# FFN activation in scalar-and-tensor form, and the statistics of later batches one block at a time

**Profiler page.** The page is one execution under the profiler, slowest core; times in us unless marked ns, Lnnn a source line. Parts: engine busy times, 40 slices in busy tenths (PEclk is TensorE's granted clock), DMA queues, the critical chain, the costliest instruction groups (busy, mean ns, idle before and its releaser), DMA issues.

```text
span 1180.8 us, 27065 instructions
## 1 busy us (share of the span) xinstructions
PE 1137.7 (96%) x7456; PEld 1015.9 (86%) x7456; DVE 1014.6 (86%) x2814; ACT 939.7 (80%) x3398; POOL 742.9 (63%) x938
## 2 busy tenths in 40 slices
PE   5689999999999999999999999999999999999997
PEld 4578898898888899999888899999988888988886
DVE  5899988878999977787899997888789999899984
ACT  5677888878888878977888887887788887788873
POOL 5788877767776645654666664665566665665641
PEclk9899999999999999999999999999999999999999
DMA  3763534534232142443322142243322212212111
GB/s 114 227 215 104 173 127 140 193 112 144 95 106 93 63 152 68 147 137 108 109 73 99 32 139 81 90 157 104 126 73 79 93 63 99 90 64 72 42 39 36
DMA packets 79361, 126.27 MB, mean 107 GB/s; under 512 B 5840, under 2 KB 49872, under 8 KB 74352
## 3 DMA queue, kind: packets, MB, share of 16 engines
q1 hardware_dynamic: 78176, 122.31, 31.8%
q10 hardware_dynamic: 816, 1.57, 0.4%
q0 software_dynamic: 224, 0.66, 0.2%
HBM read 87.82 MB, written 36.70 MB: 105 GB/s over the span
## 4 chain that ended last, share of the span: by engine, by line
PE 72%; DVE 18%; issue 5%; ACT 2%; DMA 1%; SPq 0%; DVEq 0%; POOL 0%; ACTq 0%
PE bank_t L677 9%; PE bank_q L546 5%; PE bank_o L548 5%; PE bank_o L546 5%; PE bank_o L547 5%; PE bank_q L548 5%; PE bank_q L547 5%; PE bank_s L546 4%; PE bank_s L548 4%; PE bank_s L547 4%; PE bank_y L714 4%; PE bank_y L716 4%; PE bank_y L715 4%; DVE probs L880 3%; PE bank_q L635 3%
## 5 line engine op out<-in xcount | busy, mean ns | idle before, releaser
L1456 POOL TENSOR_SCALAR probs<-probs,inv_sum 128x256 f32<-128x256 f32 (+3 forms) x512 | 288.0, 572 | 225.5 <-DVE inv_sum L889 225.5
L880 DVE CUSTOM_DVE_ANT_0 probs<-bank_s,maskf,q_scale 128x256 f32<-128x256 f32 (+3 forms) x512 | 277.2, 542 | 29.9 <-PE bank_s L659 28.9
L896 DVE TENSOR_TENSOR pT_lo<-bank_t,pT_hi 128x384 fp32r<-128x384 f32 (+2 forms) x512 | 231.1, 452 | 73.4 <-ACT pT_hi L1253 73.2
L1238 ACT ACTIVATE probs<-probs,exp_bias 128x256 f32<-128x256 f32 (+3 forms) x512 | 284.2, 559 | 5.9 <-DVE exp_bias L880 4.1
L1253 ACT ACTIVATE pT_hi<-bank_t 128x384 fp32r<-128x384 f32 (+2 forms) x512 | 208.7, 408 | 57.1 <-PE bank_t L677 57.0
L677 PE MATMUL bank_t<-idf,probs 128*128 128x128 f32 x1280 | 223.8, 273 | 4.2 <-POOL probs L1456 2.5
L1439 POOL TENSOR_TENSOR rope_a<-rope_a,rope_b 128x512 f32<-128x512 f32 x128 | 165.0, 1289 | 51.9 <-DVE rope_b L815 51.6
L1426 POOL TENSOR_TENSOR q_scale<-q_meansq,neg_half 128x4 f32<-128x4 f32 x128 | 131.3, 1026 | 65.2 <-DVE q_meansq L845 64.1
L714 PE MATMUL bank_y<-wo_sb,oT_hi 128*128 128x256 f32 x512 | 158.7, 310 | 4.0 <-DVE oT_lo L903 3.7
L677 PEld LDWEIGHTS bank_t<-idf,probs 128*128 128x128 f32 x1280 | 154.7, 141 | 7.4 <-issue 3.5
L546 PE MATMUL bank_s<-kt_ring,q_hi 128*128 128x256 f32 (+2 forms) x384 | 150.8, 393 | 1.2 <-DVE exp_bias L880 0.7
(11 more groups left out here) (212 smaller groups left out, 2918.8 us busy)
## 6 DMA issues: line engine op xcount, KB each, us to landing
wq_sb<-wq_split SPq DMA_DIRECT2D x24, 1024.0 KB, 5.2
wo_sb<-wo_split SPq DMA_DIRECT2D x96, 256.0 KB, 2.7
wq_split<-wq_sb SPq DMA_DIRECT2D x8, 1024.0 KB, 5.7
wo_split<-wo_sb SPq DMA_DIRECT2D x32, 256.0 KB, 2.2
kt_ring<-kt_split SPq DMA_DIRECT2D x15, 512.0 KB, 3.4
wkv<-wkv_split SPq DMA_DIRECT2D x6, 1024.0 KB, 5.7
v_cur<-v_split SPq DMA_DIRECT2D x15, 384.0 KB, 2.9
wo_raw<-in_wo SPq DMA_DIRECT2D x32, 128.0 KB, 2.4
```

The lines of the kernel that those rows point to most:

```text
L880: dve.tensor_tensor_reduce(probs[:, r, tri(i)], bank_s[i % 2][:, 0:w], maskf[:, S - w:S], scale=q_scale[:, q % 2, i, n % 4:n % 4 + 1], sca ...
L896: dve.tensor_tensor(p_blocks(pT_lo, r, i, w), bank_t[i % 2][:, 0:w * P].rearrange("p (j t) -> p j t", t=P), p_blocks(pT_hi, r, i, w).bitca ...
L1238: act.activation(p, p, ACT.Exp, bias=exp_bias[:, n % 2, i:i + 1], scale=-1.0, accum_out=row_sum[:, n % 2, i:i + 1]).then_inc(exp_done[i], 1)
L1456: pool.tensor_scalar(p, p, inv_sum[:, n % 2, i:i + 1], 1.0, ALU.mult, ALU.mult).then_inc(probs_ready[i], 1)
```

**Old kernel.**

- time, median of 3 runs: 1183.39 us (1181.66 to 1183.73)
- profiled execution: 1182.57 us, span 1180.8 us
- PE busy: 1137.7 us (96%)
- DVE busy: 1014.6 us (86%)
- ACT busy: 939.7 us (80%)
- POOL busy: 742.9 us (63%)
- chain that ended last, by engine: PE 72%, DVE 18%, issue 5%, ACT 2%, DMA 1%
- from one L973 to the next in FFN steps: 308.30 to 325.50 us: 17.2 us for two steps

**Reference program.**

```python
xn = _layernorm(x, axis=-1)
x = x + attn(xn) + ffn(xn)
# attn: q = rms_norm(xn @ Wq), k = rms_norm(xn @ Wk), v = xn @ Wv, rope(q, k),
#       causal softmax(q k^T / sqrt(128)) @ v, @ Wo
# ffn, operands of every product rounded to fp8 e4m3:
ff_gate = _qdot(x, w_gating[0])
ff1 = _qdot(x, w_gating[1])
activations = gelu(ff_gate) * ff1
outputs = _qdot(activations, w_linear)
```

**Modification.** Three of the six instructions of the activation take the form with two tensors and a scalar (`scalar_tensor_tensor`): the two that had two tensors get a multiplication by 1.0 ahead of their operation, and the bitwise and with a constant gets the same tensor as a second operand, and-ed again. The statistics of batches 1 to 3 are split: block 0 runs three steps ahead of the one that held all four, and one further block in each of the three steps that follow (`t + 7`, `t + 6`, `t + 5`, `t + 4`). Blocks 0 and 2 stand after `masked_min(t, 2)`, 1 and 3 where all four stood.

```diff
+            def ln_block(b, j):
+                if b == 0:
+                    dve.wait_ge(x0_in[j], 16)
+                else:
+                    dve.wait_ge(x_in[b % YR], 16 * (b // YR + (1 if b % YR else 0)))
+                return dve.bn_stats(bn[:, j], y_sb[:, b % YR, j])
+
             def ln_statistics(b):
                 for j in range(NB):
-                    if b == 0:
-                        dve.wait_ge(x0_in[j], 16)
-                    elif j == 0:
-                        dve.wait_ge(x_in[b % YR], 16 * (b // YR + (1 if b % YR else 0)))
-                    i = dve.bn_stats(bn[:, j], y_sb[:, b % YR, j])
+                    i = ln_block(b, j)
                 i.then_inc(ln_chain, 1)
...
-                    dve.tensor_tensor(act_b[:], act_b[:], up_b[:, n % 2], ALU.mult).then_inc(act_prod, 1)
+                    dve.scalar_tensor_tensor(act_b[:], act_b[:], 1.0, up_b[:, n % 2], ALU.mult, ALU.mult).then_inc(act_prod, 1)
...
-                    dve.tensor_scalar(act_magic[:].bitcast(U16), act_b[:].bitcast(U16), 0x7F80, None, ALU.bitwise_and).then_inc(act_exp, 1)
+                    dve.scalar_tensor_tensor(act_magic[:].bitcast(U16), act_b[:].bitcast(U16), 0x7F80, act_b[:].bitcast(U16), ALU.bitwise_and,
+                                             ALU.bitwise_and).then_inc(act_exp, 1)
...
-                    dve.tensor_tensor(act8[:, hc], act_b[:], act_magic[:], ALU.subtract).then_inc(act_done, 1)
+                    dve.scalar_tensor_tensor(act8[:, hc], act_b[:], 1.0, act_magic[:], ALU.mult, ALU.subtract).then_inc(act_done, 1)
...
+            def ln_block_at(t, j):
+                b = batch_at(t, "L", 0)
+                if b:
+                    i = ln_block(b, j)
+                    if j == NB - 1:
+                        i.then_inc(ln_chain, 1)
...
                 masked_min(t, 3)
-                layernorm(t + 4, 0)
+                ln_block_at(t + 6, 1)
+                ln_block_at(t + 4, 3)
                 act_first_at(t - 3, 2)
...
                 masked_min(t, 2)
+                ln_block_at(t + 7, 0)
+                ln_block_at(t + 5, 2)
                 pT_low(t - 1, 1)
```

**Forecast.** The prediction took TensorE as the floor in the FFN steps, its idle time capping the gain. It counted 5 us for the activation and 0.5 us for the statistics: 1183.4 - 5.5 = 1178 us, between 1172.5 and 1182.5.

**Outcome.** New time over old: 1.0157, so slower.

The kernel with the change took 1201.6 us (median of 4 runs, 1200.79 to 1201.88) against 1182.8 us before (4 runs): a ratio of 1.0157, 95% interval 1.0145 to 1.0169. It is 18.8 us slower.

A forecast was written before the change was run, and what follows sets the result against it.

The forecast's parts named there:

- the price of the form: In the activation, three VectorE instructions of 939, 850 and 845 ns would take 680, saving 594 ns a chunk, 19.0 us.
- VectorE and TensorE are nearly balanced in the FFN steps: In the first FFN stretch, VectorE is busy for 124.58 of 130 us and TensorE, the floor, for 128.00.
- capped by TensorE's idle time: In the FFN steps, TensorE idles 2.71 in 250 us, so about 6 us can be had; 5 us counted.
- The way to a slower end: Activation form costs 950 ns on 16-bit operands, 216 ns more a chunk: about 1188 us; slower by over 0.2%, chance 0.11.
- the statistics are nearly free: Moving three of four 415 ns blocks from one step, for three batches, shifts 3.7 us of VectorE; 0.5 us gain counted.

**Why the prediction was wrong.**

**The main cause.** The change is 18.8 us slower (1201.6 against 1182.8 us, ratio 1.0157) because the scalar-and-tensor form needs some 680 ns for the 128x512 16-bit elements for which the two-tensor form needed 416 and the tensor-and-constant form 280 (the shortest of 32 in the traces), and because VectorE sets the pace where two of the three instructions stand. A chunk of 128 hidden features takes two steps of the main loop. The multiplication and the bitwise and stand in the first, ahead of the instruction (into `q_lo`) that TensorE's query projection waits for, and that wait grew from 6.4 to 19.9 us; the subtraction stands in the second, which has room. With the bitwise and alone in the new form the kernel took 10.2 us more, with the multiplication alone 6.8 us, with the subtraction alone 1.0 us, which is within the noise.

**The step that failed: the price of the form.** The prediction compared the means of the old instructions (bitwise and 939, multiplication 850, subtraction 845 ns) with the 680 ns of another instruction of the activation that already had the new form, and counted 594 ns saved for a chunk. The two prices were not alike. The means hold a wait, of about 410 to 790 ns from the shortest to the median, until GpSimd's running instruction ends; the 680 ns hold none, as that instruction shows 671 to 689 ns wherever it was timed. The new form waits just as long (the bitwise and 788 ns before and 812 after, from its shortest to its median), and its work on top is longer: 955 ns more for a chunk, 30.6 us in all, instead of 19.0 us less. The spread of durations in the trace before, 280 to 1098 ns for one instruction of one shape, was the sign.

The Trainium skill, "VectorE: DVE Perf Modes", section "The perf-mode tier table", puts `tensor_tensor` on bf16 data in SBUF at twice and `tensor_scalar` at four times the plain rate. The traces agree, for the bitwise and on uint16 too: after the end of GpSimd's instruction the old multiplication needed 0.27 us and the old bitwise and 0.15 us, and both need 0.55 us in the new form.

**Right: VectorE and TensorE are nearly balanced in the FFN steps.** The prediction said that a gain would be capped by TensorE's idle time, which no run tests; a loss had no such cap. The multiplication, the bitwise and and the scaling behind them grew by 681 ns in the first step of a chunk, and 18.8 / 32 = 588 ns of it reached the time. An extra statistics instruction of 487 ns behind the scaling, with the activation unchanged, cost 10.9 us. What counts seems to be the time ahead of `q_lo`: in the kernel after, the chunk that begins at 342.50 us has one statistics block of 0.42 us behind `q_lo` in its first step and another in its second, and the next chunk begins 17.84 us later, against 17.82 us for the chunk before.

**The way to a slower end: in part luck.** The prediction named a form that costs more on 16-bit operands than on f32, at 950 ns and 1188 us. The direction came out, the mechanism did not: at its shortest the form took 680 and 683 ns on 16-bit operands, as with the f32 operand, and the means of 1112 to 1358 ns are this work with the wait on top.

**Right in the time, wrong in its ground: the statistics are nearly free.** The prediction counted 0.5 us of gain, because the steps that held the four blocks carry no activation. With the statistics alone spread over four steps the kernel took 1182.33 us against 1183.21, ratio 0.9995 (0.9986 to 1.0005). But in the kernel before the blocks of batches 2 and 3 do stand between activation instructions, in the second step of a chunk:

```profile
366.49 0.86 DVE L987 TENSOR_TENSOR act<-act_b,act_magic 128x512 bf16<-128x512 bf16 x1
...
368.85 1.40 DVE L772 BATCH_NORM_STATS2 bn<-y_sb 128x6 f32<-128x256 f32 x4
...
371.30 0.68 DVE L966 SCALAR_TENSOR_TENSOR act_b<-gate_t,gate_b 128x512 bf16<-128x512 f32 x1
```

That their move changed nothing fits the room of that step, where the 8.5 us that the subtraction's new form added cost 1.0 us.

**What the longer hold on GpSimd adds.** With extra statistics instructions (341, 492 and 341 ns, of which some 70 ns each overlap with the next instruction) behind the three, and the activation as before, the kernel took only 6.4 us more, since the waits for GpSimd in the bitwise and and in the scaling shrank by 435 ns together. In the new form they did not shrink: the longer instruction delays GpSimd by the same time, whose normalisation went from 0.76 to 1.02 us and whose subtraction from 0.79 to 1.19, and the next wait is as long as ever. TensorE itself waits no longer for GpSimd's normalised softmax rows (2.5 us in all before, 2.4 after). So the hold is not the cost by itself, but it keeps the cost from being taken up. That the two engines hold each other up is read from when their instructions end; no run took GpSimd's work away.

**What to carry to other kernels.**

Before an instruction's mean is compared with another's, look at the shortest and the longest of its kind: a spread of 280 to 1098 ns for one shape can mean, as it did here, that a wait for another engine is in it, and a new form that works longer then keeps the wait and adds its work. A slower form is paid almost in full where its engine paces the step (here 588 of 681 ns for a chunk), and hardly at all one step later (1.0 of 8.5 us). Time added to an engine can also vanish into waits that it already had, so a pad that is to price an engine's time belongs behind the last such wait.

**What the runs showed of the hardware.**

That the activation's multiplication and bitwise and on VectorE last until GpSimd's running 128x512 instruction ends, and then for their own 0.15 to 0.55 us, was not expected, nor that GpSimd's next one is then held in turn. The statistics over a constant tile, with one tensor read, showed no such wait: 341 ns for 185 columns and 492 ns for 330, while GpSimd was at work on its tiles.

The Trainium skill, "SBUF — State Buffer", section "SBUF: two separate sides", describes this as a lock on a shared port pair that one of the two engines holds for its whole instruction while the other blocks. The traces agree for GpSimd's work on 128x512 tiles (449 to 812 ns of waiting). They differ for its power of 128x4 elements, recorded as 1.02 us long. The timeline of the kernel after, one such meeting:

```profile
337.19 1.02 POOL L1440 TENSOR_TENSOR q_scale<-q_meansq,neg_half 128x4 f32<-128x4 f32 x1
...
337.88 0.68 DVE L969 SCALAR_TENSOR_TENSOR act_b<-gate_t,gate_b 128x512 bf16<-128x512 f32 x1
```

VectorE's instruction starts 0.33 us before GpSimd's ends, with two tensors from SBUF, and takes its usual 680 ns; with the 0.55 us that the form needed after the end of a 128x512 instruction it would have been 0.88 us. For how long a short operand keeps the way shut, these runs do not tell.
